# Attention on one core: DMA spreads the query and key parts, scores run one unit ahead, TensorE gets unread matmuls, and ScalarE copies the outputs

### What does this kernel compute?

```python
def _L0_attn_ref(x, Wq, bq, Wk, bk, Wv, bv, Wo, bo, sample_idx):
    ...
    K_sample = K[:, :, sample_idx, :]
    QK_s = jnp.einsum('bhld,bhsd->bhls', Q, K_sample) * scale
    M = QK_s.max(axis=-1) - QK_s.mean(axis=-1)
    _, top_idx = jax.lax.top_k(M, U)
    Q_red = jnp.take_along_axis(Q, top_idx[..., None], axis=2)
    scores = jnp.einsum('bhud,bhld->bhul', Q_red, K) * scale
    attn = jax.nn.softmax(scores, axis=-1)
    out_red = jnp.einsum('bhul,bhld->bhud', attn, V)
    out = jnp.broadcast_to(V.mean(axis=2, keepdims=True), (Bv, N_HEADS, Lv, HEAD_DIM))
    ...
    out = out.at[bi, hi, top_idx].set(out_red)
    out = out.transpose(0, 2, 1, 3).reshape(Bv, Lv, D_MODEL)
    return jnp.einsum('bld,de->ble', out, Wo) + bo
x = _layernorm(x + _L0_attn_ref(x, ...), axis=-1)
# then two stages of expert layers, each with a residual and a layernorm
```

### What does the change do?

DMA takes over the spreading: the high and low parts are stored in device memory (`q_parts`, `k_parts`) and read back into `QS` and `KS`; the 24 matmuls and 12 copies that did it per chunk are gone. So that each read is a block of whole rows, the columns of the query and key weights and biases are put in another order on the host. The mean of the values is one matmul of 8 rows, stored and broadcast by DMA. TensorE makes the scores of unit u+1 ahead of the turn of unit u, and one to three matmuls of 512 columns into the turn's PSUM tile, whose results are overwritten unread, stand ahead of its wait for the exponential (`FILL`). ScalarE in place of VectorE copies the output tiles; VectorE divides them one unit earlier than it mixes them, and takes the residual a unit earlier. The unit to which some items belong changes too. The diff, cut to its core (sizes of tiles, semaphores, and constants that are no longer made are left out):

```diff
 SLOTS = [
     ["A xT", "F mT", "A xS"],
     ["A q", "A k0"],
-    ["A v", "A k1"],
-    ["A sq0", "A sq1", "F sel"],
-    ["A sq2", "A sq3", "A sk00", "A sk01"],
-    ["F aT", "A sk10", "F y", "A sk11"],
-    ["A sk20", "A sk21", "A sk30"],
-    ["A vm", "A sk31", "F x1T"],
+    ["A k1", "A v"],
+    ["F sel", "A vm"],
+    [],
+    ["F aT", "F y"],
+    [],
+    ["F x1T"],
 ]
+FILL = (1, 1, 2, 2, 3, 1, 3, 2)
...
@@ -243,9 +250,57 @@
                 sp.wait_ge(x1_made, c + 1)
                 sp.dma_start(k.x1_rows[c], x1s[:]).then_inc(x1_kept, 16)
+            def spread_queries_and_keys(c):
+                m, par = c + 1, (c + 1) % 2
+                wait(sp, q_spread, 128 * m)
+                wait(sp, k_spread, 128 * m)
+                def store_part(rows, parts, number):
+                    sp.dma_start(rows[par, :, number].rearrange("j r n -> r j n"), parts[:].rearrange("p b l -> p (b l)")).then_inc(parts_stored, 16)
+                def spread_parts(tile, rows, first, done):
+                    for copy in range(2):
+                        for j in range(4):
+                            row = 32 * j + 2 * HD * copy
+                            block = rows[par, j, first[copy]:first[copy] + 2]
+                            sp.dma_start(tile[row:row + 2 * HD, par].rearrange("p t b l -> p (t b l)"),
+                                         block.rearrange("a (d t) n -> (a d) (t n)", t=4)).then_inc(done, 16)
+                sp.wait_ge(hi_made, 3 * m + 1)
+                store_part(k.q_parts, qhi, 0)
+                store_part(k.q_parts, qhi, 2)
+                b, n = spare_bank(c, "A q")
+                sp.wait_ge(emptied[b], n)
+                store_part(k.q_parts, qlo, 1)
+                wait(sp, scored, UNITS * c)
+                sp.wait_ge(parts_stored, 80 * m + 48)
+                spread_parts(QS, k.q_parts, (0, 1), q_spread)
+                sp.wait_ge(hi_made, 3 * m + 3)
+                store_part(k.k_parts, khi, 0)
+                for name in ("A k0", "A k1"):
+                    b, n = spare_bank(c, name)
+                    sp.wait_ge(emptied[b], n)
+                store_part(k.k_parts, klo, 1)
+                sp.wait_ge(parts_stored, 80 * m + 80)
+                spread_parts(KS, k.k_parts, (0, 0), k_spread)
+                b, n = spare_bank(c, "A vm")
+                sp.wait_ge(emptied[b], n)
+                sp.dma_start(k.vm_rows[par], vmean[:]).then_inc(vm_stored, 16)
+                if c >= 1:
+                    b, n = spare_bank(c, "F aT")
+                    sp.wait_ge(filled[b], n)
+                sp.wait_ge(vm_stored, 16 * m + 16)
+                wait(sp, vm_spread, 32 * m)
+                for b2 in range(2):
+                    src = k.vm_rows[par].rearrange("(t b) d -> b t d", b=2)
+                    sp.dma_start(att[L * b2:L * b2 + L, par], src[b2].partition_broadcast(L)).then_inc(vm_spread, 16)
             load(0, 0)
             load(1, 1)
             for c in range(-1, NCH + 1):
+                if c + 1 < NCH:
+                    spread_queries_and_keys(c)
                 if 0 <= c + 1 < len(pieces):
                     stage_weights(c + 1)
...
@@ -359,23 +405,7 @@
                                 last = pe.matmul(bank[L * hh:L * hh + L, L * n:L * n + L], xT[:, n, 0:L],
                                                  wvh[:, :, hh, :], start=True, stop=True)
                     elif name == "A vm":
-                        for n in range(BC):
-                            mean = xT[:, n, KW - 1:KW].to_broadcast([P, L])
-                            last = pe.matmul(bank[L * (n % 2):L * (n % 2) + L, P * (n // 2):P * (n // 2) + P],
-                                             mean, Wv[:], start=True, stop=True)
-                    elif name[:4] == "A sq":
-                        t = int(name[4])
-                        kept("A q")
-                        pe.matmul(bank[:], rep[:, 0, t], qhi[:].rearrange("p b l -> p (b l)"), start=True, stop=False)
-                        last = pe.matmul(bank[:], rep[:, 1, t], qlo[:].rearrange("p b l -> p (b l)"),
-                                         start=False, stop=True)
-                    elif name[:4] == "A sk":
-                        t, h = int(name[4]), int(name[5])
-                        kept("A k1")
-                        pe.matmul(bank[:, 0:4 * SW], rep[:, 2, t], khi[:, 4 * h:4 * h + 4, 0:SW],
-                                  start=True, stop=False)
-                        last = pe.matmul(bank[:, 0:4 * SW], rep[:, 3, t], klo[:, 4 * h:4 * h + 4, 0:SW],
-                                         start=False, stop=True)
+                        last = pe.matmul(bank[0:BC, 0:D], xT[:, :, KW - 1], Wv[:], start=True, stop=True)
                     elif name == "F mT":
                         pe.wait_ge(scores_read, UNITS * c)
                         last = pe.matmul(bank[0:TC * H, 0:P], M[:, prv], ident[:], start=True, stop=True)
@@ -401,13 +431,8 @@
                     t, jp = u // 2, u % 2
                     if u == 0:
-
-                        if isinstance(c, int) and c == 0:
-                            for name in ("A sk30", "A sk31"):
-                                b, n = spare_bank(-1, name)
-                                pe.wait_ge(emptied[b], n)
-                        else:
-                            pe.wait_ge(probs, UNITS * c)
+                        pe.wait_ge(q_spread, 128 * (c + 1))
+                        pe.wait_ge(k_spread, 128 * (c + 1))
                     wait(pe, scores_read, UNITS * c + u - 1)
                     for tt in range(4):
                         for jj in range(2):
@@ -421,8 +446,11 @@
                 def turn(u):
                     g = UNITS * c + u - 1
+                    wait(pe, turned_kept, g)
+                    for _ in range(FILL[u % UNITS] + (2 if c == NCH - 1 else 0)):
+                        pe.matmul(psP[:].rearrange("p q l -> p (q l)"), QS[:, par, 0, 0:2, :].rearrange("p b l -> p (b l)"),
+                                  QS[:, par, 1].rearrange("p b l -> p (b l)"), start=True, stop=True)
                     pe.wait_ge(probs, g + 1)
-                    wait(pe, turned_kept, g)
                     for q in range(4):
                         last = pe.transpose(psP[:, q], PR[:, (u - 1) % 2, 2 * q:2 * q + 2, :].rearrange("p a l -> p (a l)"),
                                             ident[:])
@@ -446,7 +474,10 @@
                 for u in range(UNITS):
                     if scores:
-                        score(u)
+                        if u == 0:
+                            score(0)
+                        if u + 1 < UNITS:
+                            score(u + 1)
                     if (scores and u >= 1) or (u == 0 and finish):
                         turn(u)
...
@@ -480,11 +511,12 @@
                         act.copy(xT[:, :, L:KW], bank[:, 0:BC * SELW].rearrange("p (b s) -> p b s", s=SELW)
                                  ).then_inc(emptied[b], 1)
                     elif name == "A q":
+                        wait(act, parts_stored, 80 * (c + 1))
                         act.activation(qhi[:], bank[:].rearrange("p (b l) -> p b l", l=L), ACT.Identity,
                                        bias=bqs[:, 0:1]).then_inc(hi_made, 1)
                     elif name in ("A k0", "A k1"):
                         h = int(name[-1])
-                        act.activation(khi[:, 4 * h:4 * h + 4], bank[:, 0:4 * KW].rearrange("p (b s) -> p b s", s=KW),
...
@@ -495,14 +527,8 @@
                         last.then_inc(emptied[b], 1)
                     elif name == "A vm":
-                        act.copy(att[:, nxt], bank[:].rearrange("p (t d) -> p t d", t=TC)).then_inc(emptied[b], 1)
-                    elif name[:4] == "A sq":
-                        act.copy(QS[:, nxt, int(name[4])], bank[:].rearrange("p (b l) -> p b l", l=L)
-                                 ).then_inc(emptied[b], 1)
-                    elif name[:4] == "A sk":
-                        t, h = int(name[4]), int(name[5])
-                        act.copy(KS[:, nxt, t, 4 * h:4 * h + 4], bank[:, 0:4 * SW].rearrange("p (b s) -> p b s", s=SW)
-                                 ).then_inc(emptied[b], 1)
+                        wait(act, vm_stored, 16 * (c + 1))
+                        act.copy(vmean[:], bank[0:BC, 0:D]).then_inc(emptied[b], 1)
                     elif name == "F aT":
                         act.copy(attT[:], bank[:]).then_inc(emptied[b], 1)
                     elif name == "F x1T":
@@ -510,6 +536,15 @@
                         act.copy(x1T[:], bank[:]).then_inc(emptied[b], 1)
                         act.wait_ge(emptied[b], n)
                         act.copy(XTh[:, bass.ds((c - 1) * CW, CW)], x1T[:]).then_inc(hi_kept, 1)
+                def read_out(u):
+                    tile = (u - 4) // 2 % TC
+                    side = par if u >= 4 else prv
+                    act.wait_ge(weighed, UNITS * c + u - 2)
```

(66 more changed lines are left out.)

### What did one profiled run look like?

How to read it: one execution, slowest core, us unless ns; L and a number is a source line. 1 busy time by engine, 2 the same in 40 slices (tenths; PEclk the granted TensorE clock), 3 DMA queues, 4 the chain that set the end, 5 groups by cost and what they waited for, 6 DMA issues and landing times. The chain is left out here.

```text
span 1335.2 us, 27381 instructions
## 1 busy us (share of the span) xinstructions
PE 1192.0 (89%) x9714; PEld 883.4 (66%) x9714; DVE 1029.5 (77%) x2688; ACT 789.5 (59%) x1506; POOL 466.6 (35%) x438
## 2 busy tenths in 40 slices
PE   4888888888888885599999999999968999999996
PEld 2656666566666654477777777777746777787774
DVE  1777777777777775588888888888846898898886
ACT  3677777677767762355555555645434666656664
POOL 3011111211121111366666566666642323332332
PEclk9999999999999985699999999999988999999998
DMA  1000000000001000333323343333206444444441
GB/s 50 18 26 25 26 25 26 23 24 23 24 23 38 22 16 9 112 119 115 110 89 112 110 124 97 96 122 122 81 18 162 131 139 132 133 139 133 133 138 27
DMA packets 87737, 103.28 MB, mean 77 GB/s; under 512 B 27056, under 2 KB 45232, under 8 KB 87600
## 3 DMA queue, kind: packets, MB, share of 16 engines
q1 hardware_dynamic: 87600, 101.52, 25.5%
HBM read 88.11 MB, written 13.37 MB: 76 GB/s over the span
## 5 line engine op out<-in xcount | busy, mean ns | idle before, releaser
L854 POOL TENSOR_TENSOR hl<-hg,hh 128x512 fp32r<-128x512 f32 x176 | 235.6, 1350 | 173.6 <-ACT hh L952 171.6
L952 ACT CAST hh<-hg 128x512 fp32r<-128x512 f32 x256 | 158.2, 618 | 183.0 <-DVE hg L1019 182.9
L1019 DVE SCALAR_TENSOR_TENSOR hg<-psH,gs 128x512 f32<-128x512 f32 x256 | 175.2, 685 | 58.1 <-PE psH L916 51.8
L1302 ACT ACTIVATE sg<-psgate 128x512 f32<-128x512 f32 x144 | 85.8, 596 | 87.2 <-PE psup L1263 84.8
L427 PE MATMUL psP<-ident,PR 128*128 128x128 f32 x512 | 93.1, 310 | 42.7 <-ACT PR L525 42.7
L1348 DVE TENSOR_TENSOR tu<-sg,cwb 128x512 f32<-128x512 f32 x128 | 93.8, 733 | 41.9 <-issue 24.1
L1242 POOL TENSOR_TENSOR hl<-hg,hh 128x512 fp32r<-128x512 f32 x48 | 66.6, 1388 | 164.2 <-ACT hh L1309 162.3
L285 POOL TENSOR_TENSOR rstd<-vare,minus_half 128x4 f32<-128x4 f32 x16 | 16.3, 1018 | 305.6 <-DVE vare L666 305.6
L441 PEld LDWEIGHTS psO<-VB,PT 128*64 128x64 f32 x2048 | 77.3, 142 | 58.7 <-ACT PT L519 29.8
L519 ACT COPY PT<-psP 128x512 f32<-128x512 f32 x128 | 74.8, 584 | 63.7 <-PE psP L427 63.7
L914 PE MATMUL psH<-XTh,Winh 128*128 128x512 f32 x256 | 109.8, 429 | 0.0
(11 more groups left out here) (193 smaller groups left out, 2938.4 us busy)
## 6 DMA issues: line engine op xcount, KB each, us to landing
gs<-gate_rows SPq DMA_DIRECT2D x128, 256.0 KB, 3.9
cwb<-cw_rows SPq DMA_DIRECT2D x256, 128.0 KB, 3.0
xr<-x_rows SPq DMA_DIRECT2D x32, 256.0 KB, 2.7
xin<-in_x SPq DMA_DIRECT2D x32, 128.0 KB, 2.8
x_rows<-x1s SPq DMA_DIRECT2D x16, 256.0 KB, 2.7
x_rows<-x2s SPq DMA_DIRECT2D x16, 256.0 KB, 4.6
out<-x3s SPq DMA_DIRECT2D x32, 128.0 KB, 2.5
wts<-in_ctx SPq DMA_DIRECT2D x32, 64.0 KB, 3.7
```

The costliest lines, as they stand in the source:

```text
L854: pool.tensor_tensor(hl[:, u % 4], hg[:, u % 4], hh[:, u % 4].bitcast(F32), ALU.subtract).then_inc(lo_made["gpsimd"], 1)
L952: act.copy(hh[:, u % 4], hg[:, u % 4]).then_inc(hi_made, 1)
L1019: stt(hg[:, u % 4], psH[g % HELD][:], 0.0, gs[:, u // 2], ALU.max, ALU.mult).then_inc(gated, 1)
```

### How long did it take before?

| what | value |
|---|---|
| median of 3 runs | 1338.77 us (1334.74 to 1339.05) |
| the profiled execution | 1336.98 us, span 1335.2 us |
| busy, share of the span: TensorE (PE) | 1192.0 us, 89% |
| VectorE (DVE) | 1029.5 us, 77% |
| ScalarE (ACT) | 789.5 us, 59% |
| GpSimd (POOL) | 466.6 us, 35% |
| mean granted TensorE clock | 0.949 of full speed |

### What did the forecast say?

VectorE was to become attention's floor at 23.1 us per chunk, a chunk falling from 30.6 to 27.5 us: 3.1 saved sixteen times, 50 us, less perhaps 3 in the first chunk. Forecast 1290 us, range 1250 to 1326.

### What happened to the run time?

New time over old: 1.0124, so slower.

The changed kernel takes 1352.80 us (median of 4, 1351.95 to 1356.93), beside 1337.09 us (median of 4) for the kernel before: 1.0124 times the time, 95% interval 1.0095 to 1.0154. It is slower by 1.2%; 1290 us, in a range from 1250 to 1326, had been forecast. With a band of 2% this is "the same", to which the forecast gave a chance of 0.06.

The account below looks back on a forecast made before the run.

Parts of the forecast that it names:

- The granted clock, 0.96 in the stretch, should hold: In attention: TensorE's granted clock stays at the 0.96 of the profiled stretch, because TensorE stays equally dense.
- VectorE becomes the floor at 23.1 us: Per attention chunk: VectorE, 23.1 us busy, becomes the floor; taking back about 4.5 us of gaps gives 27.5 us, 3.1 saved.
- TensorE loses 10.5 us per chunk and gains at most 5.7: Per attention chunk: TensorE loses 3.0 + 5.6 + 1.9 us of matmuls, gains at most 5.7 unread; about 22 us remain.
- Scores one unit ahead: Within attention units: early scores should remove VectorE's 3.0 us wait per chunk and much of TensorE's 2.5 us exponential wait.
- Unread matmuls that find the exponential finished delay the turn: Inside one unit on TensorE: unread matmuls delay the turn when the exponential is already finished; no separate size given.
- The first chunk pays perhaps 3 us: At attention's start: the first chunk pays perhaps 3 us, because DMA must store and spread before its first score.
- The strongest case against: At chunk edges: a chain of some 27 DMA issues arrives about 4 us late; a chunk takes some 31.5 us, kernel near 1353.

### Why was the prediction wrong?

The main cause of the measured outcome, 1352.8 us in place of 1337.1, is TensorE's clock. By the trace's count the change takes 38 matmuls per chunk off TensorE, puts 15 unread ones back and leaves units 5 to 7 of each chunk thin (in the chunk edge at 212 to 224 us, 3.2, 3.0 and 2.6 us busy of each 4). The half clock that is granted after that, over the next chunk's long float32 matmuls, costs more than the change saves. With six more unread matmuls in units 6 and 7, and nothing else altered, the changed kernel took 1321.0 us, 32 us less, at a mean clock of 0.97 in place of 0.86 in the steady part of attention (95 to 480 us). The same six in other units were not tried.

Per chunk, from one scaling of the layernorm to that of the next chunk (ScalarE does it once per chunk), as a mean of 13 chunks and for chunks that had the full clock throughout:

| | as measured | at full clock | cost of the clock |
|---|---|---|---|
| before | 30.66 us | 29.72 us | 0.94 us |
| after | 31.15 us | 28.80 us | 2.35 us |

The 29.72 is the kernel before with nine unread matmuls per chunk added; its one chunk at full clock without them took 29.65. The 28.80 was measured in three versions of the changed kernel (scores put back, scores made across the chunk edge too, six more unread matmuls), as it had no such chunk itself. The change saves 0.92 us per chunk at full clock (0.85 by the 29.65) and pays 1.41 us more for the clock. Of the 18 us by which the next stage starts later, 11.5 are lost up to the first chunk's layernorm, and 6.4 in the 13 chunks behind it: 12 saved at full clock, 18 paid for the clock.

- *"The granted clock, 0.96 in the stretch, should hold, as TensorE stays equally dense."* This is the step that failed and turned the sign. TensorE's average busy share did fall only from 88% to 84% in the steady part, but it hid both that the end of the chunk had become thin and that half-rate matmuls count as busy: after the change, stretches at clock 0.50 show TensorE busy 4.00 of 4 us. Half clock filled 28% of the steady part, up from 10%.
- *VectorE becomes the floor at 23.1 us, gaps add about 4.5, a chunk takes 27.5 us, 3.1 saved.* Mis-sized. VectorE's share was right, 22.9 us, but the time beside it is 5.9: at full clock a chunk takes 28.80 us, and the saving against the kernel before at full clock is 0.92 us; over 16 chunks that is 15 us, not 50. VectorE alone is not the floor: in unit 4, read at full clock, scores, unread matmuls, turn, ScalarE's two copies and weighing follow each other on TensorE in 3.1 us, with the exponential done before the turn could start. Spreading matmuls that the change removes stood between turn and weighing, where TensorE waits for ScalarE's copy anyway: in unit 4 at full clock the weighing starts 1.45 us after the turn with four of them in between, before the change, and 1.54 us after it with none. Taking those four out gained nothing there. That the same holds for the others and explains the small saving is argued, as no run took them away alone.
- *TensorE loses 10.5 us per chunk and gains at most 5.7, from 26.8 to about 22 us.* At full clock it went from 25.8 to 23.4 us: 2.4 us less, not 4.8. The sum added up the mean times of single matmuls, which overlap in the trace: one unread matmul shows 0.39 us, three in a row 0.82 and not 1.17.
- *Scores one unit ahead should remove VectorE's wait and much of the wait for the exponential.* The waits shrank, and nothing came of it: with the scores put back into their own unit the changed kernel took 1354.3 us in place of 1352.8, and a full-clock chunk 28.80 us in both orders. Carrying scores ahead across the chunk edge as well gave 6 us.
- *Unread matmuls that find the exponential finished delay the turn.* They do, by up to 0.65 us in unit 4, but a chunk at full clock takes 28.80 us with 15 of them and with 21, and without any the kernel took 1404.2 us, at a mean clock of 0.67 in place of 0.86.
- *The first chunk pays perhaps 3 us.* It paid 11.5. The first scores come 5.6 us later (38.9 in place of 33.3 us), since the parts must be stored and read back while TensorE idles for 14.9 us; the other 5.9 us lie between first scores and first layernorm rows, behind a half clock that lasts until 48 us. With TensorE kept busy through that wait, first scores to first layernorm rows took 50.5 us, as before the change (50.8), not 56.7. That alone did not shorten the kernel (1353.8 us): the 13 chunks behind took 3.5 us longer, at a mean clock of 0.85.
- *The strongest case against: spread parts arriving 4 us late in every chunk, 1353 us.* The time was right by luck and the reason wrong. After the start TensorE stood still before a chunk's first scores once, for 3.1 us in the second chunk; the profile names no releaser, but the last reads of the parts had been issued 4.8 us before, and such reads took 4.1 us to land (median). The wait never came back in the steady part.

The page "TensorE: Matmul & The Clock Gate" of the Trainium skill, in "HAM oscillation — how this bites in real kernels", prices half clock at the throttled time times one half. By it 28% of 31.15 us, 8.7 us, would be an estimated 4.4 us per chunk; the measured 2.35 us is about half of that. The measurement decides: here the rule was an upper bound.

### What carries over to other kernels?

Before taking work off TensorE, look at the granted clock in short stretches and not at the stage's average: work that stands in a wait can cost nothing, and it may be what keeps the clock up. Compare two versions at the same clock, by chunks that had it in full; here that showed a gain of 0.9 us per chunk where the plain times showed a loss of 0.5. And where one engine runs a sequence with a copy by another engine in the middle of it, moving other work ahead did not shorten it here.

### What did the runs show of the hardware?

Matmuls whose results nobody reads made both kernels faster: 32 us for six more per chunk in the changed one, 10 us for nine per chunk in the one before. The thin stretch was at the end of a chunk, and the price was paid by the next one's first items. Eight float32 matmuls of 74 columns (xS, L391 in the changed kernel) took 1.99 us from 228.05 us at half clock, and 1.11 us from 155.06 us in the run that kept the clock.

What half clock cost was not in proportion to its length. Two chunks of the changed kernel, one after the other (columns: stretch, length, PE, PEld, DVE, ACT, POOL busy, granted clock, DMA share, GB/s):

```profile
156.05:186.55 30.50, 25.55 (x375) 18.52 (x375) 22.90 (x69) 17.28 (x37) 5.54 (x6) 0.89 0.44 107
186.55:220.31 33.76, 28.82 (x375) 20.53 (x375) 22.97 (x69) 17.28 (x36) 5.58 (x6) 0.80 0.41 97
```

By these clocks the first had half clock for about 6.7 us and the second for about 13.5 us. Beside the 28.80 us at full clock they lost 1.7 and 5.0 us.
